# First X load split 16 + 112 partitions, and alphas loaded as 16 parts

### What does this kernel compute?

```python
def reference(r_initial, r_X, L0_rec_alphas, L0_rec_bias):
    ...
        B, D = (16384, 2048)
        scale = X @ alphas
        return initial * scale + X + bias
```

### What was edited?

The first load of the program, X of the first half tile, becomes two transfers: 16 partitions (4 rows of each, as before) with a semaphore of their own, `opening_loaded`, and then the other 112 partitions with the old semaphore. VectorE waits for the new semaphore once, before its loop. Alphas goes to SBUF in 16 parts of 128 elements with gaps of 4, the layout that bias already has; the bias staging moves by 64 elements, and the matmuls of alphas read four of these parts each. All else stays.

```diff
--- before.py
+++ after.py
@@ -14,6 +14,8 @@
 PAD = 4
 DMA_DONE = 16
 
+OPENING = 16
+
 
 def rec_scale_program(nc, initial, X, alphas, bias, out):
 
@@ -55,13 +57,17 @@
 
         PART = D // SPRAY
         staging = x_tiles[0:1, SLOTS - 1].rearrange("p r d -> p (r d)")
-        alphas_row = staging[:, 0:D]
-        bias_row = staging[:, D:D + SPRAY * (PART + PAD)].rearrange("p (a d) -> p a d", a=SPRAY)[:, :, 0:PART]
+        STAGED = SPRAY * (PART + PAD)
+        alphas_row, bias_row = [
+            staging[:, v * STAGED:(v + 1) * STAGED].rearrange("p (a d) -> p a d", a=SPRAY)[:, :, 0:PART]
+            for v in range(2)]
 
         alphas_loaded, bias_loaded = sem("alphas_loaded"), sem("bias_loaded")
         ones_ready = sem("ones_ready")
         alphas_spread, bias_spread = sem("alphas_spread"), sem("bias_spread")
         bias_ready = sem("bias_ready")
+
+        opening_loaded = sem("opening_loaded")
         x_loaded = [sem(f"x_loaded{s}") for s in range(SLOTS)]
 
         second_loaded = sem("second_loaded")
@@ -104,7 +110,10 @@
             def store(n, s):
                 sp.dma_start(tile_of(out, n), x_tiles[:, s]).then_inc(stored[s], DMA_DONE)
 
-            sp.dma_start(x_tiles[:, 0, half(0)], tile_of(X, 0)[:, half(0)]).then_inc(x_loaded[0], DMA_DONE)
+            sp.dma_start(x_tiles[0:OPENING, 0, half(0)],
+                         tile_of(X, 0)[0:OPENING, half(0)]).then_inc(opening_loaded, DMA_DONE)
+            sp.dma_start(x_tiles[OPENING:, 0, half(0)],
+                         tile_of(X, 0)[OPENING:, half(0)]).then_inc(x_loaded[0], DMA_DONE)
             sp.dma_start(x_tiles[:, 0, half(1)], tile_of(X, 0)[:, half(1)]).then_inc(second_loaded, DMA_DONE)
             load_init(0, 0, 0)
             load_init(0, 0, 1)
@@ -154,7 +163,7 @@
             pe.wait_ge(ones_ready, 1)
             pe.wait_ge(alphas_loaded, DMA_DONE)
             for b in range(BANKS):
-                nc.tensor.matmul(alphas_all[:, b * BANK:(b + 1) * BANK], ones[:], alphas_row[:, b * BANK:(b + 1) * BANK],
+                nc.tensor.matmul(alphas_all[:, b * BANK:(b + 1) * BANK], ones[:], bank_of_row(alphas_row, b),
                                  start=True, stop=True).then_inc(alphas_spread, 1)
             pe.wait_ge(bias_loaded, DMA_DONE)
             for b in range(BANKS):
@@ -165,6 +174,7 @@
         def _(dve):
 
             dve.wait_ge(bias_ready, BANKS)
+            dve.wait_ge(opening_loaded, DMA_DONE)
 
 
             with dve.Fori(1, PASSES + 1) as k:
@@ -220,7 +230,7 @@
             def parts_of(vector):
                 return vector.rearrange("p (a d) -> p a d", a=SPRAY)
 
-            act.dma_start(alphas_row, alphas.rearrange("d a -> a d")).then_inc(alphas_loaded, DMA_DONE)
+            act.dma_start(alphas_row, parts_of(alphas.rearrange("d a -> a d"))).then_inc(alphas_loaded, DMA_DONE)
             act.dma_start(bias_row, parts_of(bias.rearrange("(a d) -> a d", a=1))).then_inc(bias_loaded, DMA_DONE)
 
             act.wait_ge(alphas_spread, BANKS)
```

### What did one profiled run look like?

The page is one execution under the profiler, slowest core; times in us unless marked ns, Lnnn a source line. Parts: engine busy times, 40 slices in busy tenths (PEclk is TensorE's granted clock), DMA queues, the critical chain, the costliest instruction groups (busy, mean ns, idle before and its releaser), DMA issues.

```text
span 937.0 us, 806 instructions
## 1 busy us (share of the span) xinstructions
PE 14.0 (1%) x16; PEld 5.1 (1%) x16; DVE 749.0 (80%) x400; ACT 3.5 (0%) x5; POOL 286.8 (31%) x69
## 2 busy tenths in 40 slices
PE   5000000000000000000000000000000000000000
PEld 2000000000000000000000000000000000000000
DVE  2999789596895977959689596895969959599595
ACT  1000000000000000000000000000000000000000
POOL 1616070250702507025070240703407034070330
DMA  9999999999999999999999999999999999999998
GB/s 401 450 403 425 428 438 452 411 432 455 401 449 439 414 445 417 442 439 420 445 424 443 434 422 442 421 438 439 424 441 427 449 428 422 448 420 442 422 439 358
DMA packets 9826, 402.67 MB, mean 430 GB/s; under 512 B 1105, under 2 KB 1121, under 8 KB 1121
## 3 DMA queue, kind: packets, MB, share of 16 engines
q1 hardware_dynamic: 9792, 402.66, 99.7%
q10 hardware_dynamic: 34, 0.02, 0.0%
HBM read 268.45 MB, written 134.22 MB: 430 GB/s over the span
## 4 chain that ended last, share of the span: by engine, by line
DMA 69%; DVE 25%; issue 2%; PE 1%; SPq 1%; DVEq 1%; ACT 0%
DMA init_halves<-in_r_initial_dram 61%; DVE x_tiles L202 16%; DVE products L184 6%; DMA x_tiles<-in_r_X_dram 4%; DMA out_dram<-x_tiles 3%; DVE x_tiles L192 3%; PE alphas_all L157 1%; PE products L161 1%; SPq L95 1%; SPq L105 1%; DVEq L38 0%; DMA x_tiles<-in_L_rec_alphas_dram 0%; DVE scales L184 0%; DVEq L170 0%; ACT bias_all L229 0%
## 5 line engine op out<-in xcount | busy, mean ns | idle before, releaser
L216 POOL TENSOR_TENSOR x_tiles<-x_tiles,bias_all 128x2048 f32<-128x2048 f32 x64 | 286.4, 4506 | 611.4 <-DVE scales L184 611.4
L184 DVE CUSTOM_DVE_ANT_0 products<-x_tiles,alphas_all 128x2048 f32<-128x2048 f32 x128 | 293.8, 2295 | 166.5 <-DMA x_tiles<-in_r_X_dram 144.3
L202 DVE SCALAR_TENSOR_TENSOR x_tiles<-init_halves,scales,x_tiles 128x2048 f32<-128x2048 f32 x128 | 292.2, 2347 | 9.4 <-DMA init_halves<-in_r_initial_dram 9.3
L192 DVE TENSOR_TENSOR x_tiles<-x_tiles,bias_all 128x8192 f32<-128x8192 f32 x16 | 155.6, 9727 | 0.5
L184 DVE DVE_READ_ACCUMULATOR2_ANT scales<- 128x1 f32 x128 | 18.0, 140 | 0.0
L157 PE MATMUL alphas_all<-x_tiles,ones 1*128 1x512 f32 x8 | 7.2, 1072 | 2.6 <-DMA x_tiles<-in_L_rec_alphas_dram 2.6
L161 PE MATMUL products<-x_tiles,ones 1*128 1x512 f32 x8 | 7.0, 1056 | 0.0
L161 PEld LDWEIGHTS products<-x_tiles,ones 1*128 1x128 f32 x8 | 2.7, 332 | 4.2 <-issue 3.6
L157 PEld LDWEIGHTS alphas_all<-x_tiles,ones 1*128 1x128 f32 x8 | 2.5, 326 | 5.7 <-issue 5.7
L229 ACT COPY bias_all<-products 128x512 f32<-128x512 f32 x4 | 2.2, 587 | 2.1 <-PE products L161 2.1
L229 ACT ACT_TABLE_LOAD x1 | 1.3, 1283 | 11.6 <-PE products L161 11.6
## 6 DMA issues: line engine op xcount, KB each, us to landing
init_halves<-in_r_initial_dram SPq DMA_DIRECT2D x32, 4096.0 KB, 39.3
x_tiles<-in_r_X_dram SPq DMA_DIRECT2D x2, 4096.0 KB, 17.0
out_dram<-x_tiles SPq DMA_DIRECT2D x4, 2048.0 KB, 10.5
x_tiles<-in_r_X_dram SPq DMA_DIRECT2D x15, 38.5
out_dram<-x_tiles SPq DMA_DIRECT2D x15, 29.5
x_tiles<-in_L_rec_alphas_dram ACTq DMA_DIRECT2D x1, 8.0 KB
x_tiles<-in_L_rec_bias_dram ACTq DMA_DIRECT2D x1, 8.0 KB, 6.9
```

Of the source, the lines that this page charges most:

```text
L184: nc.vector.tensor_tensor_reduce(out=products[:], in0=x_tiles[:, s, h * HALF_ROWS + r], in1=alphas_all[:], scale=1.0, scalar=0.0, op0=ALU. ...
L192: nc.vector.tensor_tensor(rows, rows, bias_all[:].unsqueeze(1).broadcast_to([PARTITIONS, HALF_ROWS, D]), ALU.add).then_inc(dve_shifted[s], 1)
L202: nc.vector.scalar_tensor_tensor(out=row, in0=init_halves[:, h, r], scalar=scales[:, s, h, r:r + 1], in1=row, op0=ALU.mult, op1=ALU.add).t ...
L216: nc.gpsimd.tensor_tensor(row, row, bias_all[:], ALU.add).then_inc(pool_shifted[s][r], 1)
```

### What were the times without the change?

| what | value |
|---|---|
| median of 3 runs | 939.37 us (939.35 to 939.61) |
| the profiled execution's own time | 939.17 us |
| its span in the trace | 937.0 us |
| VectorE busy | 749.0 us, 80% of the span |
| GpSimd busy | 286.8 us, 31% |
| TensorE busy | 14.0 us, 1% |
| chain that ended last | DMA 69%, VectorE 25% |
| DMA rate over the span | 430 GB/s |

### Did it help?

Run time went up by 0.8%.

The changed kernel takes 946.83 us (median of 6 runs, 946.05 to 947.19), against 939.24 us for the kernel before in the same measurements (6 runs). The ratio is 1.008, with a 95% interval of 1.0067 to 1.0093: slower by 7.6 us. The forecast was 939.4 us with no change.

A forecast was written before the change was run, and what follows sets the result against it. The prediction took the kernel to be bound by its transfers, with the large queue under way for 99.7% of the span. No queue time gained and VectorE's delay absorbed summed to 0 us: 939.4 us, range 938.0 to 941.0 us.

The forecast's parts named there:

- The kernel is bound by its transfers, and the bytes don't change: Large queue, whole span: packets under way for 99.7%, 402.66 MB; bytes and order of large loads and stores unchanged.
- Only idle time of the queue can be lost or won, so the sum is 0: Large queue: the change could fill only idle time; sum 0 us, with some tenths either way from the first packets' spread.
- 2.8 us of idle queue time: Large queue, whole span: 0.3% of 937.0 us idle, including 0.75 us before the first load, which stays.
- Alphas in parts comes later, by 1 to 2 us behind the small opening, at most by 5.1: Program start: alphas in 16 parts delays TensorE and VectorE by 1 to 2 us expected, up to 5.1 us.
- VectorE's late start is absorbed, since the queue holds 6 us of work when the first dependent load is issued: Load of initial, issued at 55.57 us: 6 us of queued work; even a 5.1 us delay leaves 0.9 us.
- the prediction's way to slower: Alphas 5.1 us late, load issued at 60.7 us too late: costs 2.5 us, 941.9 us; slower by over 0.2%: chance 0.13.
- later gaps of the same kind: Queue after the first late load: further gaps from late loads, counted within the 2.5 us of the slower case.
- The slack: Queue work left when the load of initial is issued at 55.57 us: 6 us, to X's landing at 61.5 us.

### Why was the prediction wrong, and where it was right?

The main cause of the 7.6 us is the split of the first X load by partitions: transfers to 16 and to 112 partitions move less per us than transfers to 128, and what this queue loses at the start comes back at the end. With the split alone, alphas left as it was, the kernel took 946.89 us, and the full change took 946.83 us. With the same load cut by rows, each part on all 128 partitions, and alphas in parts, it took 938.36 us, against 938.67 us for the kernel before. Most of the loss is in the 112 partitions (about 6.6 us, against about 1.9 us in the 16, by their packets), and why that transfer is slow stays open.

**The kernel is bound by its transfers, and the bytes don't change.** Right: 402.66 MB before and after, and the end moved with the queue.

**Only idle time of the queue can be lost or won, so the sum is 0.** This is the step that failed. It took a busy queue for a queue at full rate, and put the change of the queue's rate at nothing without a reason. In the first 20 us the queue was busy for 0.95 of the time after the change and 0.94 before, but moved 211 GB/s in place of 394. The 3.7 MB that are missing take 8.5 us at 430 GB/s, and the span in the trace grew by 8.3 us. The packets show it one by one: 1.21 us for 32 KB in a load of 128 partitions, 3.6 us on average in the 16 partitions, 1.8 to 2.8 us in the 112. The prediction spoke of the number of bytes and their order and never priced the shape of the two new transfers. Its 2.8 us of idle queue time was too low as well: they are the 0.3% left over from a busy share that adds up packets which overlap. By the packet records an engine was idle for about 4.4 us on average before and 4.7 us after, so the loss isn't idle time.

That the shape is the cause, and not the place at the start, the number of transfers or the memory that is read, rests on three comparisons. A cut into 64 and 64 partitions took 948.33 us, 9.7 us more than before, with packets of 2.5 us: half the rate for the whole half tile. The cut by rows cost nothing. And the same 512 KB, put in front of the unchanged kernel, cost 3.3 us when written to 16 partitions and 1.35 us when written to 128. This last pair, the only one that sets the memory read apart from the partitions written, speaks for the 16 alone.

The Trainium skill has a rule for such rates on the page SBUF — State Buffer, section "Door 1: The DMA port swizzle": the 128 partitions hang on 16 ports for transfers, partitions 0 to 15 reach 4 of them and 0 to 63 reach 8, and a transfer gets the rate of the ports that it reaches. The page measured 196 GB/s for 64 partitions at 1 MiB; here the stretches with 64 partitions show 179 to 205 GB/s, which agrees. For 16 partitions it has 104 GB/s at 1 MiB; here 512 KB to 16 partitions took 4.7 us from the start of the first packet to the end of the last in the changed kernel, 112 GB/s, and 4.1 us, 127 GB/s, in front of the unchanged kernel, which is near it and above it. The section "Can I just issue two DMAs to hit both halves?" of the same page says that two transfers on the two halves don't add up, which the cut at 64 bears out. For the 112 partitions the rule and the measurement differ: by the page's table of ports, partitions 16 to 127 reach all 16 and would get the full rate. Here they had 222 GB/s from first packet to last, where the same half tile in one transfer had 388 GB/s, and the measurement decides.

Why so wide a transfer is slow, no run here shows. It isn't an after-effect of the narrow one: behind the same 16-partition transfer, a load of 128 partitions was back at 1.2 to 1.3 us a packet after its first 16 packets, while the 112 partitions took 2.1 us up to their last. The records of the packets don't name the transfer engine or the partition, so it stays open whether several engines meet at the same part of the memory.

**Alphas in parts comes later, by 1 to 2 us behind the small opening, at most by 5.1.** Alphas did come later, but the size was off, beyond the bound too: it landed 7.3 us after its issue, and TensorE and VectorE started 5.5 us later. The slow opening (7.0 us to landing) isn't the whole reason: with the X load whole alphas took 7.5 us, and with the load cut by rows, behind a first piece that landed in 4.7 us, it took 4.9 us and TensorE still began 3.2 us later (5.81 against 2.63 us).

**VectorE's late start is absorbed, since the queue holds 6 us of work when the first dependent load is issued.** This failed too, by a smaller sum, and the prediction's way to slower (a late alphas starves the queue, 2.5 us) is what happens when it acts alone. With alphas in parts and the X load left whole, VectorE started at 23.20 us, the load of `initial` was issued at 61.29 us, and no packet with data began from 60 to 62 us; the kernel took 941.14 us, 2.5 us more. That the two 2.5 agree is partly luck: the prediction got there with later gaps of the same kind, and up to 900 us the run shows this one alone, 1.6 us of idle time for each transfer engine on average. The slack had been reckoned to the landing of the X load at 61.5 us. But in that run the engines ended their last packets of X from 60.6 us on, and the first packet of the new load began 0.96 us after its issue, so a load had to be issued by about 59.6 us to leave no gap. In the cut by rows the same load was issued at 58.76 us and nothing was lost. In the full change this cost doesn't come on top: the slow transfers held the queue back by more than VectorE was late (the last packets of this X load ended at 69.6 to 70.5 us, against 60.4 to 61.0 us before), so it still had work when the load was issued at 61.12 us (393 GB/s from 60 to 62 us).

### What carries over to other kernels?

In a kernel bound by transfers, cut a load along the free dimension (here by rows), each piece on all 128 partitions; a cut by partitions about halved the rate here, or worse, while the busy share stayed the same. Read GB/s by stretch beside the busy share, and price a new transfer by its number of partitions. Count the slack of a queue to the end of its last packets less the time that a new load needs to its first packet (about 1 us here), not to the landing.

### What did the runs show of the hardware that had not been expected?

- A transfer of 112 of 128 partitions is slow as well: most of its 32 KB packets took 1.8 to 2.8 us, against 1.21 us for 128 partitions, and the slowness ended only with the first 16 packets of the next load (1.76 us on average).
- Two transfers of 64 partitions in a row on one queue run at half the rate throughout (2.5 us a packet); the queue doesn't pair the halves.
- An 8 KB vector in one piece landed before 2.65 us even with the slow opening on the other queue, and in 16 parts 7.3 us after its issue in the changed kernel, 7.5 us with the X load whole, and 4.9 us where the X load was cut by rows, so that the X packets ahead were of 8 KB. With the X load whole, the packets of the 16 parts took 0.03 us each, but the first began only 4.2 us after the first packet of X, when 48 packets of X had begun; in one piece, with the X load split by partitions, alphas began 0.15 us before the first packet of X. So the parts wait among the packets of X.
